# A fused feed-forward, attention, feed-forward kernel: new engine queues, a swap of two loads, and two loads held until x has landed

## What was changed

The four queues are written anew; their real work is the same. Among the filler matmuls the three `keep` go, and one `fill` stands between `lora_f.0.0` and `lora_f.1.0`. On ScalarE and GpSimd `rotary_w.0.0` and `rotary_w.0.1` move back. The load of the mask and the cosine and sine tables goes ahead of that of rotary heads 4 to 7. ScalarE waits for x before it issues its two loads. Of the queues, the parts around the front and the end:

```diff
     "tensor": """
...
-        turn_h_f.1.0 lora_f.0.0 lora_f.1.0 absorb.0.0 turn_x_q.0.0 absorb.1.0 turn_x_q.1.0 qkv.0.0 qkv.1.0
-        latents.0.0 center.0.1 latents.1.0 chunk.0.0 absorb.0.1 absorb.1.1 chunk.1.0 absorb.0.2 absorb.1.2
-        keys.0.0 chunk.0.1 turn_q.0.0 absorb.0.3 absorb.1.3 turn_q.1.0 chunk.0.2 scores.0.0 keys.1.0 chunk.0.3
...
-        project.0.0 scores.1.5 turn_q.1.3 turn_p.1.1 project.0.1 turn_p.1.2 scores.1.6 turn_x_b.0.0 turn_p.1.3
-        values.1.0 values.1.1 values.1.2 values.1.3 turn_p.1.4 route_b.0.0 scores.1.7 turn_p.1.5 project.1.0
-        turn_p.1.6 values.1.4 turn_p.1.7 values.1.5 values.1.6 values.1.7 project.1.1 project.1.2 project.1.3
-        turn_h_b.0.0 keep.0.0 turn_x_b.1.0 route_b.1.0 keep.0.3 base_b.0.0 keep.0.1 base_b.1.0 lora_b.0.0
-        turn_h_b.1.0 lora_b.1.0
...
+        turn_h_f.1.0 lora_f.0.0 fill.0.9 lora_f.1.0 turn_x_q.0.0 absorb.0.0 qkv.0.0 turn_x_q.1.0 absorb.1.0
+        latents.0.0 qkv.1.0 center.0.1 latents.1.0 chunk.0.0 absorb.0.1 absorb.1.1 chunk.1.0 absorb.0.2
+        absorb.1.2 absorb.0.3 chunk.0.1 absorb.1.3 turn_q.0.0 chunk.0.2 turn_q.1.0 keys.0.0 chunk.0.3 scores.0.0
...
+        values.1.0 values.1.1 values.1.2 values.1.3 turn_p.1.4 turn_x_b.0.0 scores.1.7 turn_p.1.5 project.1.0
+        turn_p.1.6 values.1.4 route_b.0.0 turn_p.1.7 values.1.5 values.1.6 values.1.7 project.1.1 project.1.2
+        project.1.3 turn_x_b.1.0 route_b.1.0 turn_h_b.0.0 base_b.0.0 base_b.1.0 turn_h_b.1.0 lora_b.0.0
+        lora_b.1.0
     """,
     "scalar": """
...
-        rotary_w.0.0 turn_x_q.1.0 rotary_w.0.1 absorb.0.0 latents.0.0 squares.0.0 latents.1.0 squares.1.0
-        chunk.0.0 absorb.0.1 chunk.1.0 absorb.0.2 rotary_w.0.2 rotary_w.0.3 turn_q.0.0 chunk.0.1 absorb.0.3
...
+        turn_x_q.1.0 rotary_w.0.0 absorb.0.0 squares.0.0 latents.0.0 rotary_w.0.1 squares.1.0 latents.1.0
+        chunk.0.0 absorb.0.1 chunk.1.0 rotary_w.0.2 rotary_w.0.3 absorb.0.2 chunk.0.1 turn_q.0.0 absorb.0.3
...
     "vector": """
-        norm_f.0.0 norm_f.0.1 norm_f.1.0 shift_f.0.0 norm_f.1.1 shift_f.1.0 gains.0.0 gate_f.0.0 gate_f.0.1
-        gate_f.0.2 gate_f.1.0 gate_f.0.3 gate_f.1.1 gate_f.0.4 gate_f.0.5 gate_f.1.2 gate_f.0.6 gate_f.1.3
-        gate_f.1.4 gate_f.1.5 gate_f.1.6 center.0.0 add_f.0.0 norm_q.0.0 norm_q.0.1 add_f.1.0 norm_q.1.0
...
+        norm_f.0.0 norm_f.0.1 shift_f.0.0 norm_f.1.0 norm_f.1.1 shift_f.1.0 gains.0.0 gate_f.0.0 gate_f.0.1
+        gate_f.1.0 gate_f.0.2 gate_f.1.1 gate_f.0.3 gate_f.0.4 gate_f.0.5 gate_f.1.2 gate_f.0.6 gate_f.1.3
+        gate_f.1.4 gate_f.1.5 gate_f.1.6 center.0.0 add_f.0.0 add_f.1.0 norm_q.0.0 norm_q.0.1 norm_q.1.0
...
     "gpsimd": """
-        norm_f.0.0 norm_f.1.0 norm_q.0.0 rotary_w.0.0 norm_q.1.0 rotary_w.0.1 rms.0.0 rms.1.0 rotate.0.0
-        rotate.1.0 rotary_w.0.2 rotary_w.0.3 rotate.0.1 rotate.0.2 rotate.0.3 rotate.1.1 rotate.1.2 rotate.1.3
+        norm_f.0.0 norm_f.1.0 norm_q.0.0 norm_q.1.0 rotary_w.0.0 rms.0.0 rotary_w.0.1 rms.1.0 rotate.0.0
+        rotary_w.0.2 rotate.1.0 rotary_w.0.3 rotate.0.1 rotate.0.2 rotate.0.3 rotate.1.1 rotate.1.2 rotate.1.3
...
             load(rotary_raw[:, :, 0:4], rotary_in[:, :, 0:4], rotary_loaded[0])
+            load(consts[:, C_MASK:C_ALL], consts_in[:, C_MASK:C_ALL], tables_loaded)
             load(rotary_raw[:, :, 4:8], rotary_in[:, :, 4:8], rotary_loaded[1])
-            load(consts[:, C_MASK:C_ALL], consts_in[:, C_MASK:C_ALL], tables_loaded)
...
             nc.scalar.activation(table_warm[:], nhalf[:], ACT.Exp)
+            act.wait_ge(x_loaded, 16)
             act.dma_start(gains[:], gains_in).then_inc(gains_loaded, 16)
             act.dma_start(lora_t[0:R, :], lora_b).then_inc(lora_loaded, 16)
```

More of the change, by code:

```diff
@@ L64 @@
     "tensor": """
-        fill.0.6 fill.0.8 fill.0.13 fill.0.15 fill.0.24 fill.0.2 fill.0.18 fill.0.19 fill.0.11 turn_x_f.0.0
-        fill.0.25 turn_x_f.1.0 route_f.0.0 route_f.1.0 gains.0.0 base_f.0.0 center.0.0 turn_h_f.0.0 base_f.1.0
-        turn_h_f.1.0 lora_f.0.0 lora_f.1.0 absorb.0.0 turn_x_q.0.0 absorb.1.0 turn_x_q.1.0 qkv.0.0 qkv.1.0
-        latents.0.0 center.0.1 latents.1.0 chunk.0.0 absorb.0.1 absorb.1.1 chunk.1.0 absorb.0.2 absorb.1.2
-        keys.0.0 chunk.0.1 turn_q.0.0 absorb.0.3 absorb.1.3 turn_q.1.0 chunk.0.2 scores.0.0 keys.1.0 chunk.0.3
@@ L70 @@
-        turn_q.0.1 chunk.1.1 wvo.0.0 turn_q.0.2 turn_p.0.0 scores.0.1 turn_q.0.3 scores.0.2 chunk.1.2 scores.0.3
-        turn_q.1.1 scores.1.0 chunk.1.3 scores.1.1 turn_p.0.1 wvo.0.1 values.0.0 values.0.1 wvo.0.2 turn_p.0.2
-        scores.1.2 turn_q.1.2 scores.1.3 turn_p.0.3 wvo.0.3 values.0.2 values.0.3 turn_p.1.0 scores.1.4
-        project.0.0 scores.1.5 turn_q.1.3 turn_p.1.1 project.0.1 turn_p.1.2 scores.1.6 turn_x_b.0.0 turn_p.1.3
-        values.1.0 values.1.1 values.1.2 values.1.3 turn_p.1.4 route_b.0.0 scores.1.7 turn_p.1.5 project.1.0
@@ L75 @@
-        turn_p.1.6 values.1.4 turn_p.1.7 values.1.5 values.1.6 values.1.7 project.1.1 project.1.2 project.1.3
-        turn_h_b.0.0 keep.0.0 turn_x_b.1.0 route_b.1.0 keep.0.3 base_b.0.0 keep.0.1 base_b.1.0 lora_b.0.0
-        turn_h_b.1.0 lora_b.1.0
+        fill.0.13 fill.0.15 fill.0.5 fill.0.17 fill.0.3 fill.0.8 fill.0.21 fill.0.7 fill.0.6 turn_x_f.0.0
+        fill.0.4 turn_x_f.1.0 route_f.0.0 route_f.1.0 gains.0.0 base_f.0.0 center.0.0 turn_h_f.0.0 base_f.1.0
+        turn_h_f.1.0 lora_f.0.0 fill.0.9 lora_f.1.0 turn_x_q.0.0 absorb.0.0 qkv.0.0 turn_x_q.1.0 absorb.1.0
@@ new lines @@
+        latents.0.0 qkv.1.0 center.0.1 latents.1.0 chunk.0.0 absorb.0.1 absorb.1.1 chunk.1.0 absorb.0.2
+        absorb.1.2 absorb.0.3 chunk.0.1 absorb.1.3 turn_q.0.0 chunk.0.2 turn_q.1.0 keys.0.0 chunk.0.3 scores.0.0
+        keys.1.0 turn_q.0.1 chunk.1.1 scores.0.1 turn_q.0.2 wvo.0.0 turn_q.0.3 scores.0.2 chunk.1.2 turn_p.0.0
+        scores.0.3 scores.1.0 turn_p.0.1 turn_q.1.1 values.0.0 wvo.0.1 values.0.1 wvo.0.2 scores.1.1 scores.1.2
+        turn_p.0.2 turn_q.1.2 chunk.1.3 turn_p.0.3 scores.1.3 values.0.2 wvo.0.3 values.0.3 turn_p.1.0
@@ L78 @@
+        scores.1.4 turn_q.1.3 turn_p.1.1 scores.1.5 project.0.0 turn_p.1.2 scores.1.6 project.0.1 turn_p.1.3
+        values.1.0 values.1.1 values.1.2 values.1.3 turn_p.1.4 turn_x_b.0.0 scores.1.7 turn_p.1.5 project.1.0
+        turn_p.1.6 values.1.4 route_b.0.0 turn_p.1.7 values.1.5 values.1.6 values.1.7 project.1.1 project.1.2
+        project.1.3 turn_x_b.1.0 route_b.1.0 turn_h_b.0.0 base_b.0.0 base_b.1.0 turn_h_b.1.0 lora_b.0.0
+        lora_b.1.0
     """,
@@ L80 @@
         turn_x_f.0.0 turn_x_f.1.0 gate_f.0.0 gate_f.1.0 gains.0.0 turn_h_f.0.0 turn_h_f.1.0 turn_x_q.0.0
-        rotary_w.0.0 turn_x_q.1.0 rotary_w.0.1 absorb.0.0 latents.0.0 squares.0.0 latents.1.0 squares.1.0
-        chunk.0.0 absorb.0.1 chunk.1.0 absorb.0.2 rotary_w.0.2 rotary_w.0.3 turn_q.0.0 chunk.0.1 absorb.0.3
-        keys.0.0 chunk.0.2 turn_q.1.0 chunk.0.3 exps.0.0 keys.1.0 turn_q.0.1 chunk.1.1 turn_q.0.2 turn_p.0.0
-        turn_q.0.3 exps.0.1 chunk.1.2 exps.0.2 wvo.0.0 exps.0.3 turn_q.1.1 turn_p.0.1 exps.1.0 wvo.0.1 chunk.1.3
@@ new lines @@
+        chunk.0.2 turn_q.1.0 keys.0.0 chunk.0.3 keys.1.0 turn_q.0.1 exps.0.0 turn_q.0.2 chunk.1.1 turn_q.0.3
+        wvo.0.0 exps.0.1 chunk.1.2 turn_p.0.0 exps.0.2 turn_p.0.1 turn_q.1.1 exps.0.3 wvo.0.1 exps.1.0 wvo.0.2
+        o.0.0 turn_p.0.2 turn_q.1.2 chunk.1.3 exps.1.1 turn_p.0.3 exps.1.2 turn_p.1.0 wvo.0.3 o.0.1 turn_q.1.3
+        turn_p.1.1 exps.1.3 turn_p.1.2 exps.1.4 exps.1.5 turn_p.1.3 exps.1.6 o.1.0 turn_p.1.4 turn_x_b.0.0
+        turn_p.1.5 exps.1.7 turn_p.1.6 gate_b.0.0 turn_p.1.7 o.1.1 o.1.2 o.1.3 turn_x_b.1.0 gate_b.1.0
@@ L89 @@
+        turn_h_b.0.0 turn_h_b.1.0
     """,
     "vector": """
-        norm_f.0.0 norm_f.0.1 norm_f.1.0 shift_f.0.0 norm_f.1.1 shift_f.1.0 gains.0.0 gate_f.0.0 gate_f.0.1
-        gate_f.0.2 gate_f.1.0 gate_f.0.3 gate_f.1.1 gate_f.0.4 gate_f.0.5 gate_f.1.2 gate_f.0.6 gate_f.1.3
-        gate_f.1.4 gate_f.1.5 gate_f.1.6 center.0.0 add_f.0.0 norm_q.0.0 norm_q.0.1 add_f.1.0 norm_q.1.0
-        norm_q.1.1 raw.0.0 absorb.0.0 raw.1.0 latents.0.0 center.0.1 latents.1.0 key_rotary.0.0 key_rotary.1.0
-        rotate.0.0 keys.0.0 absorb.0.1 keys.1.0 rotate.1.0 absorb.0.2 absorb.0.3 keys_low.0.0 rotate.0.1
@@ new lines @@
+        gate_f.1.4 gate_f.1.5 gate_f.1.6 center.0.0 add_f.0.0 add_f.1.0 norm_q.0.0 norm_q.0.1 norm_q.1.0
+        norm_q.1.1 raw.0.0 absorb.0.0 raw.1.0 latents.0.0 key_rotary.0.0 center.0.1 latents.1.0 rotate.0.0
+        keys.0.0 absorb.0.1 rotate.1.0 absorb.0.2 absorb.0.3 key_rotary.1.0 rotate.0.1 keys.1.0 turn_q.1.0
+        rotate.0.2 scores.0.0 keys_low.0.0 rotate.0.3 scores.0.1 invert.0.0 scale_p.0.0 rotate.1.1 wvo.0.0
+        scores.0.2 invert.0.1 keys_low.1.0 scale_p.0.1 scores.0.3 invert.0.2 rotate.1.2 scores.1.0 turn_q.1.1
@@ new lines @@
+        scale_p.0.2 invert.0.3 wvo.0.1 scores.1.1 invert.1.0 scale_p.0.3 o.0.0 scores.1.2 scale_p.1.0 rotate.1.3
```

(9 more changed lines are left out.)

## The computation

```python
def ffn(x):                                  # 256 tokens per core, 256 -> 256, R = 64, K = 8
    logits = repeat(sigmoid(x @ router_W.T), 2) + biases
    top_v, top_i = top_k(logits, 8)
    sparse = zeros(N, 64).at[rows, top_i].set(top_v)
    gating = sparse / sum(sparse) * 8
    return x @ base_W.T + 2.0 * ((x @ A.T * gating) @ B.T)

def attn(x):                                 # 16 heads, causal, latent queries (192) and keys (64)
    q = (rmsnorm(x @ w_qa.T) * g_qa) @ w_qb.T            # per head 128 plain + 64 rotary
    ckv = x @ w_kva.T                                    # 64 latent + 64 rotary key
    kv = (rmsnorm(ckv[:64]) * g_kva) @ w_kvb.T           # per head 128 key + 128 value
    p = softmax(mask([q_nope, rope(q_pe)] @ [k_nope, rope(k_pe)].T * 192 ** -0.5))
    return (p @ v) @ w_o.T

x = x + 0.5 * ffn(layernorm(x))
x = x + attn(layernorm(x))
x = x + 0.5 * ffn(layernorm(x))
```

## The kernel as it stood

| what | value |
|---|---|
| time, median of 3 runs | 80.15 us (80.1 to 82.39) |
| profiled execution, its own time | 79.93 us |
| its span, slowest core | 78.1 us (cores 76.1 to 78.1) |
| TensorE matmul busy | 71.5 us (91%) |
| VectorE busy | 52.1 us (67%) |
| ScalarE busy | 47.0 us (60%) |
| GpSimd busy | 26.4 us (34%) |
| granted TensorE clock, cores | 0.991 to 1.000 |

### Profiler output for the unedited kernel

The page is one execution under the profiler, slowest core; times in us unless marked ns, Lnnn a source line. Parts: engine busy times, 40 slices in busy tenths (PEclk is TensorE's granted clock), DMA queues, the critical chain, the costliest instruction groups (busy, mean ns, idle before and its releaser), DMA issues.

```text
span 78.1 us, 1858 instructions; the slowest of 8 cores (76.1 to 78.1 us)
## 1 busy us (share of the span) xinstructions
PE 71.5 (91%) x610; PEld 59.1 (76%) x610; DVE 52.1 (67%) x228; ACT 47.0 (60%) x140; POOL 26.4 (34%) x52
## 2 busy tenths in 40 slices
PE   4999899999999899899999999999999999978930
PEld 4987665867778787659898779799988997948610
DVE  0091896658999066372858999999969669653830
ACT  6103411565657755885999999995988685512010
POOL 5045000599767977517330305300005200004000
PEclk9999999999999999999999999999999999999999
DMA  1779987999999820000000000000000000000011
GB/s 22 208 138 278 280 193 134 301 312 334 274 342 375 369 117 17 0 4 0 0 4 0 8 0 0 0 4 8 0 0 0 0 0 0 8 0 0 0 67 67
DMA packets 3321, 7.56 MB, mean 97 GB/s; under 512 B 560, under 2 KB 1904, under 8 KB 3184
## 3 DMA queue, kind: packets, MB, share of 16 engines
q1 hardware_dynamic: 3088, 7.31, 31.2%
q10 hardware_dynamic: 224, 0.13, 0.7%
HBM read 7.18 MB, written 0.26 MB: 95 GB/s over the span
## 4 chain that ended last, share of the span: by engine, by line
PE 72%; DMA 9%; DVE 5%; issue 4%; ACT 3%; SPq 3%; ACTq 0%
PE bank L766 15%; PE bank L930 11%; PE bank L900 9%; DMA qkv_wt<-in_qkv_w 9%; PE bank L961 7%; PE bank L866 6%; PE bank L881 5%; PE bank L976 4%; PE bank L805 3%; PE bank L785 3%; PE bank L815 3%; PE bank L838 3%; SPq L292 3%; PE bank L979 2%; ACT qb_nope L459 1%
## 5 line engine op out<-in xcount | busy, mean ns | idle before, releaser
L459 ACT ACTIVATE qb_nope<-qb_nope,low 128x128 f32<-128x128 f32 (+1 forms) x32 | 14.3, 449 | 0.3 <-DVE low L682 0.2
L682 DVE CUSTOM_DVE_ANT_0 qb_nope<-bank,consts 128x128 f32<-128x128 f32 (+1 forms) x32 | 9.8, 354 | 3.5 <-issue 3.5
L364 POOL TENSOR_TENSOR qnat<-qr 128x256 f32<-128x256 f32 x8 | 5.9, 733 | 9.3 <-DVE qr L671 9.3
L468 ACT COPY probT<-bank 128x512 f32<-128x512 f32 x12 | 7.1, 593 | 2.3 <-PE bank L766 2.1
L697 DVE TENSOR_TENSOR qb_nope<-qb_nope,inv 128x512 f32<-128x512 f32 x12 | 8.0, 684 | 0.1
L360 POOL TENSOR_TENSOR qr<-qnat,consts 128x256 f32<-128x256 f32 x8 | 6.4, 806 | 4.7 <-ACT qnat L442 4.7
L766 PE MATMUL bank<-consts,qb_nope 128*128 128x128 f32 x48 | 7.4, 277 | 0.2 <-DVE qb_nope L697 0.2
L442 ACT ACTIVATE qnat<-bank,rms 128x512 f32<-128x512 f32 x8 | 5.5, 686 | 3.0 <-PE bank L900 3.0
L331 POOL TENSOR_SCALAR b_var<-b_mv 128x1 f32<-128x1 f32 x2 | 0.8, 424 | 18.6 <-DVE b_mv L555 18.6
L900 PE MATMUL bank<-wq_hi,qlT 128*128 128x512 f32 x16 | 6.9, 433 | 0.0
L961 PE MATMUL bank<-probT,kc 128*64 128x128 f32 x96 | 6.3, 277 | 0.0
(11 more groups left out here) (150 smaller groups left out, 179.8 us busy)
## 6 DMA issues: line engine op xcount, KB each, us to landing
wo_t<-in_wo_t SPq DMA_DIRECT2D x1, 2048.0 KB, 18.1
qb_nope<-in_qb_nope SPq DMA_DIRECT2D x2, 384.0 KB, 9.5
qb_nope<-in_qb_nope SPq DMA_DIRECT2D x1, 768.0 KB, 11.8
wk_raw<-in_wk SPq DMA_DIRECT2D x1, 512.0 KB, 9.2
rotary_raw<-in_rotary SPq DMA_DIRECT2D x2, 256.0 KB, 9.8
rotary_raw<-in_rotary SPq DMA_DIRECT2D x1, 512.0 KB, 13.0
wv_raw<-in_wv SPq DMA_DIRECT2D x1, 512.0 KB, 13.8
qkv_wt<-in_qkv_w SPq DMA_DIRECT2D x1, 320.0 KB, 7.0
```

Source lines behind the costliest of these rows:

```text
L364: nc.gpsimd.tensor_tensor(qnat[:, n % QBUF, :, KL:KD], qr1[:, n % 2], qr2[:, n % 2], ALU.add).then_inc(rot_ready, 1)
L459: last = nc.scalar.activation(prob[:, n % BUF, part], neg[:, n % BUF, part], ACT.Exp, scale=-1.0, bias=low[:, t, h:h + 1], accum_out=den[: ...
L468: nc.scalar.copy(probT[:, n % BUF, :], probT_ps[:]).then_inc(probT_ready, 1)
L682: last = nc.vector.tensor_tensor_reduce(neg[:, n % BUF, part], score_ps[n % 2][:, part], mask[:, S - width:S], 1.0, BIG, ALU.add, ALU.min, ...
```

## Forecast, written ahead of the run

TensorE, busy from about 20 to 62 us, was taken as the bound, plus the front feeding it and the tail. The sum was 80.15 - 0.1 - 0.1 - 0.2 + 0.1 = 79.85 us; predicted 79.9 us, range 79.0 to 81.4 us.

## On the chip

Run time went up by 5.9%.

The changed kernel took 84.98 us as a median of 4 runs (84.33 to 86.37), against 80.3 us for the kernel before in the same runs. The ratio is 1.0592, with a 95% interval of 1.0462 to 1.0722: slower by about 6%. The forecast was 79.9 us, with 81.4 us as its upper end.

What follows compares the result with a forecast made beforehand.

Steps and rivals of the forecast that it cites:

- how long gains takes once it is issued late: Front: gains issued at about 4.05 us takes 3.3 us, landing at 7.4 us, or 8.0 us with some contention.
- the strongest way to slower: Front: gains queues behind loads in flight, takes 5.4 us, lands at 9.45 us; gate 1.85 us late; 81.5 us total.
- a late gate: Front: VectorE's first gate step, started at 8.10 us before, delayed about 0.4 us by the gdiag products, hidden behind centring.
- the forecast saving of 0.3 us (0.4%): Whole kernel: 80.15 us before, less 0.1, 0.1 and 0.2 us, plus 0.1 us at the last store, giving 79.85 us.
- terms of 0.1 and 0.2 us: Savings: 0.1 us for x1's second half, 0.1 us from 25 to 35 us, 0.2 us near the end; last store +0.1 us.
- The wait near the end: From 62 to 66 us: route_b.0.0 moves behind scores.1.7, filling TensorE's 0.18 us hole before the last turn_p; 0.2 us saved.
- 0.1 us saved there: From 25 to 35 us: TensorE idles 0.2 + 0.34 us; 0.1 us saved, as GpSimd's later rotate.1.0 may add a wait.

## Review

### Why the prediction was wrong

**The main cause.** The changed kernel is slower by 5.9% (ratio 1.0592) because the load of gains (65 KB) was made to wait for x and went out at 3.35 to 4.01 us instead of 1.03 us, among the large weight loads. It then took 5.0 to 8.3 us instead of 2.5 to 3.3 us. Only the wait was needed for that: the kernel before with this wait alone came out at 1.0493 of its time (1.0428 to 1.0558), and the changed kernel without the wait at 1.0001 (0.9954 to 1.0047). That the weight loads in flight delay it is shown by holding them back until gains has landed: gains, issued at 3.35 to 3.77 us, then took 3.3 to 3.9 us on every core. With gains issued at once and only the load of lora_b (64 KB) behind the wait, the ratio was 1.0064 (1.0020 to 1.0108).

**The term that was mis-sized: how long gains takes once it is issued late.** The forecast took the 3.3 us of the early issue and added 0.6 us for contention, so that gains would land at 8.0 us, with a loss hidden behind the centring matmuls. On the slowest core it took 8.3 us and landed at 12.0 us. VectorE makes the tile gdiag from gains ahead of its first gate step, and TensorE has a matmul on gdiag. The first gate step ran at 12.42 us instead of 8.10 us and TensorE's matmul on gdiag at 12.56 us instead of 8.02 us. The mechanism was the one given as the strongest way to slower, but that was sized at 5.4 us, the time of 96 KB issued before 3 us, and came to 81.5 us; the stated range ended below even this. The trace of the kernel before had the better neighbours: the loads issued between 2.93 us (qkv_wt) and 4.03 us (wk_raw) took

```profile
wk_raw<-in_wk SPq DMA_DIRECT2D x1, 512.0 KB, 9.2
...
qkv_wt<-in_qkv_w SPq DMA_DIRECT2D x1, 320.0 KB, 7.0
```

**The overlap that could not hold.** The forecast let the centring matmuls, which hold TensorE from 9.96 to 11.3 us in the kernel before, hide a late gate. But the matmul on gdiag stands ahead of the base matmuls and the centring in TensorE's queue, and the centring waits for its result besides. So a late gains holds back the centring too: it began at 15.28 us instead of 9.96 us and hid nothing. Landing at 8.0 us, as forecast, gains would have cost next to nothing even so, by an estimate from the trace of before: the matmul on gdiag would have come some 0.5 us later, and the centring waited 0.44 us for qkv_wt anyway. The load of qkv_wt was expected within 0.2 us of its time, as nothing ahead of it was thought to change; but the two loads of ScalarE (129 KB) had been issued ahead of it, and in the changed kernel it landed at 9.3 us instead of 9.9 us on the slowest core.

**The cost that was left out: TensorE's clock in the front.** The forecast looked at TensorE's clock only for the three removed keep matmuls near the end. But TensorE idled for 4.81 us ahead of the matmul on gdiag, and the granted clock was 0.53 from 10 to 15 us and 0.78 from 15 to 20 us on the slowest core. From that matmul to x1's first half it took 6.45 us; with 20 filler matmuls put into the wait, and the clock at 1.00, it took 4.30 us on that kernel's slowest core, as it did on cores 0 and 5 of the changed kernel, whose clock stayed at 1.00. The kernel with the fillers had a ratio of 1.0313 (1.0208 to 1.0419) with gains just as late, against 1.0592 (1.0462 to 1.0722): as an estimate from the two ratios, roughly half of the loss is the clock's.

**The sum on the slowest core.** The matmul on gdiag came 4.54 us later (8.02 to 12.56 us). From there to x1's first half it took 6.45 us instead of 4.84 us, 1.61 us more. Together x1 came 6.15 us later, and the rest took 64.59 us instead of 65.24 us, 0.65 us less: 5.5 us in the span (78.1 to 83.6 us). The part of TensorE's clock is larger than 1.61 us, as the 4.84 us of before also hold a wait of 0.44 us for qkv_wt.

**What was right.** Taking the queues and the swap of the loads for worth little was right: without the wait they give a ratio of 1.0001 (0.9954 to 1.0047). The interval takes in the forecast saving of 0.3 us (0.4%), whose terms of 0.1 and 0.2 us are too small to be told apart. The wait near the end, 0.18 us ahead of the last transpose of probabilities, was gone, as said.

**What else was missed.** In the kernel without the wait ScalarE stood 2.14 us before the last rotary roundings, whose load had not landed, and TensorE idled 0.89 us and 0.41 us behind it, on its slowest core. The forecast had counted 0.1 us saved there. In the changed kernel everything in the front is later, and ScalarE has no wait for a load from 20 to 40 us. The clock at the end was forecast to stay at 1.00 without the keep matmuls. On the slowest core it was 0.91 from 75 us on, where the kernel before had 1.00 from 69 us on. It cost nothing that shows: from the second half of x2 (x after the attention) to the end it took 8.93 us (74.67 to 83.6) instead of 9.07 us (69.03 to 78.1). The keep matmuls were not put back alone.

**What stays open.** The new queues and the swap of the loads were not run apart from each other, so that one may gain what the other loses. Whether gains is late by the loads issued ahead of it or also by those issued behind it was not run apart either. What the wait could bring, an earlier x, hardly showed: x took 2.6 to 3.3 us over the eight cores both before and after, and on the slowest core 3.0 us instead of 3.3 us.

### What to carry to other kernels

A small load that an early step needs belongs ahead of the large ones: its own queue does not shield it from loads on another, and its time is better read from a load issued at that moment (7.0 to 9.2 us here) than from its own earlier place (3.3 us). Before delaying a load, find its first reader and what stands behind that reader in the engine's queue; here one product on VectorE held the gate, and the matmul on it held TensorE. Moving the product back would have freed only the gate's first two steps, as the third reads gains too; it was not run. Where TensorE is left idle for microseconds, add what the lower clock costs afterwards, and test it by filling the gap.

### What the runs showed of the hardware

**Loads landed roughly in the order of issue, across the two queues.** SyncE issued qb_nope (384 KB) at 3.55 to 3.60 us in the changed kernel, in the one with the wait alone, and in the one with more filler matmuls. On the 10 cores of these where gains was issued before that, it took 5.0 to 6.9 us; on the 14 where it came after, 7.0 to 9.2 us. On all 10 gains landed ahead of qb_nope, and on 13 of the 14 behind it. An issue some 0.3 us later so goes with a load about 2 us longer; as the cores differ in other things too, that it is the order alone is not shown. On core 7 of the changed kernel qb_nope took 8.2 us from 3.56 us and gains 8.3 us from 3.71 us. The Trainium skill, page "DMA: Bandwidth & Descriptors", section "Issuing engines are not separate DMA queues", says that DMAs of ScalarE, SyncE and GpSimd run on the same 16 engines and interleave; the traces agree, with 5.0 to 8.3 us for ScalarE's load of gains beside SyncE's loads and 3.3 to 3.9 us with these held back. The section "Queues, rings and completion order" of that page says that each DMA engine goes in turn through the queues that have work. From that rule one would expect gains, alone with lora_b on its queue, to overtake the 384 KB issued just before it. The measured landings, at 12.00 us and near 11.8 us, do not show that, and the measurement decides. The trace shows where the time went. The profile of core 7 lists the packets of two load queues, q1 and q10; q10 has 224 packets with 0.13 MB, which is the size of gains and lora_b. None of them moved before 8.0 us, 4.3 us after the issue of gains, while q1 moved 632 packets from 3.71 to 8.0 us; from 8.0 to 12.0 us q10 moved 215 packets beside 422 of q1. Turns between the queues can thus be seen only from 8.0 us on. In the kernel before, on core 7 too, q10's first packet moved between 2.5 and 3.0 us, for an issue at 1.03 us, and with the later loads held back between 5.5 and 6.0 us, for one at 3.76 us.

**The clock comes back late.** On the slowest core TensorE was at work from 12.56 us on, but the granted clock was still 0.50 from 16 to 17 us, 0.92 from 17 to 18 us and 1.00 behind that; the base matmuls of 13.57 us took 1.91 us against 1.03 us at 17.40 us. The cores with a shorter wait differ: core 0 idled 1.36 us ahead of the matmul on gdiag and core 5 2.30 us, both with the granted clock at 1.00 from 5 to 20 us, while core 6, with 1.60 us, had 0.93 from 5 to 10 us and about 0.73 from 10 to 15 us. On core 6 the clock stood at 0.50 from 9.5 to 12 us, and the step from the matmul on gdiag to x1's first half took 5.89 us instead of the 4.30 us of cores 0 and 5. So a gap of 2.30 us was free on one core, and one of 1.60 us cost the clock on another.
